# Loads of layers 1 to 3 placed by free slot, with plan durations from a trace

## The chip, the cores and the metric

The kernel runs on the 8 cores of one Trainium2 chip. Each core works on one batch element; the cores exchange nothing. A core has TensorE (PE) for matmuls, VectorE (DVE), ScalarE (ACT), GpSimd (POOL) and the sync engine (SP), which here issues nearly all DMAs. The engines run side by side, each through its own list of instructions in order, and wait for each other by semaphores. The time is that of the slowest core, in microseconds (us) of the device.

## What is computed

Four cross-attention layers follow each other. `x` is 8 x 112 x 320 (20 heads of 16), the context is 375 tokens of 512 for each batch element, and all four layers read the same context:

```python
x = _L0_xattn_ref(x, ctx_2048, ...)   # text, two sets of 4 small tokens, ip: four softmaxes, summed
x = _L1_xattn_ref(x, ctx_2048, ...)   # main tokens, and 8 tokens under a mask from boxes
x = _L2_xattn_ref(x, ctx_2048, ...)   # text and ip: two softmaxes, summed
x = _L3_xattn_ref(x, ctx_2048, ...)   # main tokens, and 4 tokens with a semantic term
# each layer, for each kind of token:
q, k, v = heads(x @ Wq), heads(ctx @ Wk), heads(ctx @ Wv)
out = softmax(q @ k.T * scale [+ mask or semantic term]) @ v
x = (sum of outs) @ Wo + bo + x
```

Queries need the x of the layer before; keys and values need only the context and the weights.

## The kernel before

Keys and values of a layer are made in *pieces*: K (keys of 128 channels, three to a layer), V and VT (values of 128 tokens, and of the text), X (rows of the small tokens), XT, VR, VW, G, I (smaller things made of them). Pieces go through two PSUM banks in one fixed sequence over all four layers (`PIECES`, line 95). Pieces of layer l + 1 fill TensorE while layer l is computed.

Weights of 128 x 4 x 320 numbers (655 KB, two DMAs each) lie in six slots (`LOADS`, lines 69 to 72, gives each weight its slot). A slot is loaded again when the last piece that reads its old weight is done. Six weights (`SPLIT`, line 77: L1_k, L1_v, L2_v, L2_vip, L3_k, L3_v) are split into a high and a low part before use: ScalarE copies the high part (step `wh`), GpSimd subtracts (step `wl`, line 1658). For the weights of values among them the slot is free after `wl` already. Slots: L2_k follows L1_k in slot 2, L2_kip follows L1_v in slot 3, L2_v and L2_vip follow S2_k and S2_v (slots 4 and 5), L3_k and L3_v follow S4_k and S4_v (slots 0 and 1). The S weights are those of small tokens; piece X of layer 1 reads all of S2 and S4.

A planner, run when the program is built, sets the order of the instructions of every engine. `make_plan` (line 266) adds steps with an engine, a duration, the steps that must come before, and, for a load, the time that its bytes take on the DMA engines. A step may belong to a chain: steps of one chain keep the order in which they were added. `Plan.order` (line 216) is a list scheduler: of the steps that can start at the earliest time, with 0.11 us of slack, it takes the one with the longest way to the end. The order on each engine is all that reaches the program; the waits are real semaphores. An engine whose next instruction must wait holds up all behind it.

All loads form one chain, `"load"`: for each layer from 1 on the query weights WQ (wait for the queries of the layer before), the layer's weights in the order of `LOADS`, then WO (waits for the output of the layer before). A load thus can't come before any load ahead of it in that line. Steps `kp` on SP, by DMAs within the core, pack the keys of layers 1 to 3 into the layout of the scores; they form their own chain.

Lines that the rows name: L707 weight loads, L718 WO, L757 WQ, L733, L739, L742 packing; L823 split pieces, L829, L834, L839, L844 plain key pieces, L855 piece X; L953 scores, L971 the maxima of each query on TensorE, L1001 scores again, with keys in rows; L1388 maxima on VectorE; L1159 copies on ScalarE, `parts<-weights` among them the step `wh`; L1658 the step `wl`.

Of the kernel before, what the change touches and what calls it, by code (L numbers as in the profile page):

```python
# [22 lines left out]
H, D = 20, 16  # L23
# [7 lines left out]
MAIN = [367, 367, 375, 371]  # L31
TWO = [True, False, True, False]
# [5 lines left out]
GROUPS, GH = 5, 4  # L38
# [139 lines left out]
def us_pe(columns, count=1, four=True):  # L178
    return count * (4 if four else 1) * max(columns, 64) / 2400 + PE_US


def us_half(columns, count=1):

    return count * max(columns, 256) / 2400 + PE_US

# [5 lines left out]
def us_dve(columns):  # L191
    return DVE_US + columns / 960
# [73 lines left out]
def make_plan():  # L266
# [9 lines left out]

    mb = 655360 / 330e3
    add("SP", "ctx", 0, 0, 1.3, [], 768000 / 330e3, "load")
    add("SP", "W", 0, "L0_kip", 1.3, [], mb, "load")
# [4 lines left out]
    for name in ("L0_v", "L0_vip", "S0_k", "S1_k"):  # L284
        add("SP", "W", 0, name, 1.1, [], mb, "load")
    add("SP", "ctx", 1, 0, 1.1, [], 768000 / 330e3, "load")

    def load_weight(name):
        before = slot_before(name)
        if only_split(before):  # L290
            last = ("wl", SPLIT.index(before), 0)
        else:
            p = last_user(before)
            last = ("kv",) + p_key(p, piece_parts(p) - 1)
        add("SP", "W", SMALL_LAYER.get(name[:2], int(name[1])), name, 1.1, [last], mb, "load")
        if name in SPLIT:
            s = SPLIT.index(name)
            p = parts_before(s)
            add("ACT", "wh", s, 0, us_act(NCK * C), [("W", int(name[1]), name), ("kv",) + p_key(p, piece_parts(p) - 1) if p else None])
            add("POOL", "wl", s, 0, us_pool(NCK * C), [("wh", s, 0)])  # L300
# [86 lines left out]
    def front(l):  # L387
        if l:
            add("SP", "WQ", l, 0, 0.7, [("Q", l - 1, 0)], 0.6 * mb, "load")
            names = [n for n, _ in LOADS if n.startswith(f"L{l}")] + SMALL_W[l]  # L390
            for name in names:
                load_weight(name)
            if l == 3:
                add("SP", "WU", l, 0, 0.7, [], 0.6 * mb, "load")
            add("SP", "WO", l, 0, 1.1, [("y", l - 1, GROUPS - 1)], 1.2 * mb, "load")
        if l == 3:
            add("POOL", "sqi", 3, 0, 0.3, [("ctx", 1, 0)])
        for p in layer_pieces(l):
            if p == ("V", 0, 0):
                load_weight("S0_v")  # L400
                load_weight("S1_v")
                add("SP", "WO", 0, 0, 1.1, [], 1.2 * mb, "load")
            piece(p)

    def back(l):
# [17 lines left out]
        for h in range(H):  # L423
            u, _ = pair_of(h)
            add("PE", "s", l, h, us_half(MAIN[l]),
                [("qc", l, h // GH), ("qd", l, h // GH), ("kcp", 0, u) if l == 0 else ("kp", l, 5 if h < 16 else 8),
                 ("mx", l, h - 2) if h > 1 else None])
            add("DVE", "mx", l, h, us_dve(MAIN[l]) + 0.1 * TWO[l], [("s", l, h)])
        for g in range(GROUPS):
# [27 lines left out]
            if l == 3:  # L457
# [7 lines left out]
                add(*("DVE", "zs") if g in SUM_ON_DVE else ("POOL", "zs"), l, g, 2 * (us_dve(448) if g in SUM_ON_DVE else us_pool(448)), [("z", l, 3 * g + 2)])  # L465
                add("PE", "N", l, g, 0.5, [("zs", l, g)])
        last_mx = ("mx", l, H - 1)
        if small:
            add("DVE", "s1", l, 0, 0.6 + 0.4 * (l == 1), [("sc", l, 0), past("mask", l, 0)]) if l < 3 else None
            if l == 3:  # L470
                add("PE", "H", l, 0, 0.5, [("oc", l, GROUPS - 1), last_mx])
                add("ACT", "root", l, 0, 1.6, [("ip", l, 0), ("e", l, CHUNKS - 1)])
# [1293 lines left out]
```

## Time and profile before

| | us |
|---|---|
| median of 3 runs (222.11 to 222.88) | 222.66 |
| the profiled execution | 221.87 |
| its span on the slowest core (cores 1 and 4) | 220.1 |
| its span on the fastest core (core 3) | 208.3 |
| TensorE busy on core 1 | 198.9 |
| VectorE, ScalarE, GpSimd busy on core 1 | 122.7, 107.3, 76.4 |

The span is the time from a core's first instruction to its last. The page of the profile cuts it into 40 slices of 5.5 us; there a digit is a share in tenths. The granted clock is the share of TensorE's full clock (2.4 GHz) that it was given; it is either full or half (1.2 GHz) at a time, so that a mean between tells how long it was at half. A busy time of TensorE says that it had something to do, not that it ran at its full clock.

### The profile page before, as it was taken

The numbers are of one execution on the slowest core, as the hardware profiler recorded it, in microseconds if no ns is written. First come the engines' busy times: TensorE is split into PE (matmuls) and PEld (weight loads), VectorE is DVE, ScalarE is ACT, GpSimd is POOL, SyncE is SP. The second block draws the span as 40 slices with busy tenths as digits, with TensorE's granted clock in tenths as the row PEclk, the third lists the DMA queues.
The fourth block names the chain that finished last, engine by engine and source line by source line (L and its number), as shares of the span: only waits on it lengthen the run. The fifth ranks groups of instructions, "written<-read, shape, count | busy, mean of one in ns | idle before, by whom it ended". The sixth has DMA issues, their size and how long they took to land.

```text
span 220.1 us, 4734 instructions; the slowest of 8 cores (208.3 to 220.1 us)
## 1 busy us (share of the span) xinstructions
PE 198.9 (90%) x1738; PEld 166.5 (76%) x1738; DVE 122.7 (56%) x329; ACT 107.3 (49%) x259; POOL 76.4 (35%) x114
## 2 busy tenths in 40 slices
PE   7639999989999995899699997999999899999982
PEld 6338777569879963688589986888989788778871
DVE  6261426587956235159914157495424746599862
ACT  2001584487841176456510378676126885645430
POOL 9990041065760003236200008265000189852000
PEclk9857999999999999589859998899999999999997
DMA  6999577798045189500551692006750000000000
GB/s 159 266 275 310 195 159 262 207 239 273 5 107 139 34 241 283 192 3 0 118 98 36 172 306 109 3 3 135 113 166 0 0 3 0 4 1 3 0 0 26
DMA packets 12242, 25.56 MB, mean 116 GB/s; under 512 B 2320, under 2 KB 3772, under 8 KB 12220
## 3 DMA queue, kind: packets, MB, share of 16 engines
q1 hardware_dynamic: 12060, 25.24, 41.5%
q8 instruction: 14, 0.23, 0.4%
q0 software_dynamic: 160, 0.02, 0.1%
q14 instruction: 8, 0.07, 0.1%
HBM read 20.72 MB, written 0.14 MB: 95 GB/s over the span
## 4 chain that ended last, share of the span: by engine, by line
PE 64%; DMA 12%; DVE 12%; ACT 4%; issue 4%; SPq 2%; DVEq 0%; ACTq 0%
PE pieces L823 11%; DMA weights<-in_L_k 8%; PE scores_t L1001 6%; PE pieces L1096 6%; PE scores L953 5%; DMA weights<-in_L_kip 5%; PE pieces L850 4%; PE misc L891 4%; PE o_acc L1022 3%; PE pieces L839 3%; PE pieces L829 3%; PE scores L1044 3%; DVE neg_max L1388 2%; ACT q_packed L1159 2%; PE scores_t L1044 2%
## 5 line engine op out<-in xcount | busy, mean ns | idle before, releaser
L1388 DVE TENSOR_REDUCE neg_max<-scores 112x1 fp32r<-112x77 f32 (+2 forms) x120 | 43.1, 407 | 28.2 <-PE scores L953 27.4
L1250 ACT ACTIVATE probs<-scores_t 128x448 f32<-128x448 f32 (+3 forms) x60 | 31.6, 538 | 15.6 <-PE scores_t L1001 15.2
L1658 POOL TENSOR_TENSOR parts<-weights,parts 128x1280 fp32r<-128x1280 f32 x6 | 17.5, 2918 | 41.8 <-ACT parts L1159 41.8
L953 PE MATMUL scores<-k_packed,q_packed 114*112 114x368 f32 (+2 forms) x80 | 28.8, 393 | 2.0 <-DVE neg_max L1388 1.8
L1001 PE MATMUL scores_t<-q_packed,k_packed 114*128 114x224 f32 (+3 forms) x120 | 24.0, 299 | 1.0 <-ACT q_packed L1159 0.9
L1001 PEld LDWEIGHTS scores_t<-q_packed,k_packed 114*128 114x128 f32 (+3 forms) x120 | 19.3, 194 | 5.2 <-issue 3.8
L632 POOL TENSOR_TENSOR parts<-probs,parts 128x448 fp32r<-128x448 f32 (+1 forms) x12 | 13.8, 1162 | 22.7 <-ACT parts L1159 22.6
L1096 PE MATMUL pieces<-parts,gram 128*128 128x448 f32 (+2 forms) x90 | 21.3, 374 | 0.1
L823 PE MATMUL pieces<-parts,ctx_parts 128*128 128x320 f32 (+4 forms) x120 | 20.6, 317 | 0.0
L953 PEld LDWEIGHTS scores<-k_packed,q_packed 114*112 114x112 f32 x80 | 14.1, 183 | 7.7 <-issue 4.7
L839 PE MATMUL pieces<-ctx,weights 128*128 128x290 f32 (+1 forms) x32 | 13.6, 564 | 5.6 <-DMA weights<-in_L_kip 3.5
L823 PEld LDWEIGHTS pieces<-parts,ctx_parts 128*128 128x128 f32 (+4 forms) x120 | 17.5, 181 | 0.3 <-issue 0.3
L1096 PEld LDWEIGHTS pieces<-parts,gram 128*128 128x128 f32 (+2 forms) x90 | 15.5, 183 | 2.6 <-issue 0.7
L1159 ACT ACTIVATE q_packed<-scores_t 50x224 fp32r<-50x224 f32 x40 | 14.1, 352 | 4.5 <-PE scores_t L905 3.2
L1159 ACT ACTIVATE q_packed<-misc 2x224 fp32r<-2x224 f32 x40 | 13.9, 347 | 4.6 <-PE misc L971 3.6
L1022 PE MATMUL o_acc<-probs,v 128*21 128x112 f32 (+3 forms) x480 | 15.5, 262 | 0.3 <-ACT o_raw L1159 0.2
L839 PEld LDWEIGHTS pieces<-ctx,weights 128*128 128x128 f32 x32 | 7.5, 258 | 8.0 <-issue 7.0
L1502 DVE TENSOR_TENSOR weights<-pieces,probs 128x448 f32<-128x448 f32 (+1 forms) x15 | 9.2, 620 | 7.5 <-PE pieces L1096 4.8
L1022 PEld LDWEIGHTS o_acc<-probs,v 128*21 128x21 f32 (+3 forms) x480 | 11.5, 102 | 1.8 <-issue 0.8
L1159 ACT ACTIVATE k_parts<-pieces 128x376 fp32r<-128x376 f32 (+1 forms) x12 | 5.1, 427 | 15.7 <-PE pieces L844 11.5
L1159 ACT ACTIVATE v<-pieces 128x320 f32<-128x320 f32 (+5 forms) x13 | 5.2, 400 | 15.5 <-PE pieces L823 12.8
L1159 ACT ACTIVATE o_raw<-o_acc 128x224 f32<-128x224 f32 (+1 forms) x20 | 6.1, 305 | 13.0 <-PE o_acc L1022 13.0
(173 smaller groups left out, 376.8 us busy)
## 6 DMA issues: line engine op xcount, KB each, us to landing
k_packed<-k_parts SPq DMA_DIRECT2D x18, 188.0 KB, 4.1
weights<-in_L_k SPq DMA_DIRECT2D x8, 320.0 KB, 6.9
weights<-in_L_v SPq DMA_DIRECT2D x8, 320.0 KB, 7.7
weights<-in_S_k SPq DMA_DIRECT2D x8, 320.0 KB, 8.4
weights<-in_S_v SPq DMA_DIRECT2D x8, 320.0 KB, 6.7
wq<-in_L_q SPq DMA_DIRECT2D x4, 480.0 KB, 8.7
wo<-in_L_o SPq DMA_DIRECT2D x4, 480.0 KB, 4.9
ctx<-in_ctx SPq DMA_DIRECT2D x4, 375.0 KB, 8.8
```

Source lines behind the costliest of these rows:

```text
L632: e.tensor_tensor(PTS[0:r, g % 2, 1, i, :], PT[(GROUPS * 3 + g) % 3][0:r, i, :], PTS[0:r, g % 2, 0, i, :], ALU.subtract).then_inc(p_low[g ...
L823: last = mm(out, left, right, start=(k == 0 and n == 0), stop=(k == NCK - 1 and n == 2))
L839: last = mm(dst[:, t0:m], w[:, k, 128 * i:128 * i + 128], ct[:, k, t0:m], start=(k == 0), stop=(k == NCK - 1))
L953: mm(SB_[0:SQ, h % 2, 0:n], QP[0:XROWS, u, half, :], KP[l % 2][0:XROWS, u, 0:n], start=True, stop=True).then_inc(s_ready, 1)
L1001: last = mm(dst[:, t, :, :], KP[l % 2][0:XROWS, 2 * g + t, 128 * c:128 * c + r], QP[0:XROWS, 2 * g + t, :, :], start=True, stop=True)
L1022: last = mm(OT[32 * j:32 * j + VW, lo:lo + SQ], VA[l % 2][0:r, c, GH * g + j, :], PT[G % 3][0:r, c, j * SQ:(j + 1) * SQ], start=(c == 0), ...
L1044: last = mm(out_bank(l, t)[:, 0:SQ], wide(WOF, g, t), OTN[:, g, :], start=(g == 0), stop=(g == GROUPS - 1 and l < 3))
L1096: last = mm(KVB[0:r, k % 2, 0:GH * SQ], GM[0:rj, a, at:at + r], PTS[0:rj, g % 2, b, j, :], start=(j == 0 and n == 0), stop=(j == i and n = ...
L1159: return nc.scalar.activation(dst, src, ACT.Copy, scale=scale)
L1250: nc.scalar.activation(PT[G % 3][0:r, c, :], ST[0:r, n % 2, 0:GH * SQ], ACT.Exp, scale=SCALE).then_inc(exp_done, 1)
L1388: last = v.tensor_reduce(MX[:, h // GH, h % 2, h % GH // 2, s:s + 1], SB_[0:SQ, h % 2, t0:t1], AX.X, ALU.max, negate=True)
L1658: g_.tensor_tensor(WS[:, l % 2, 1, :, :], W[:, SLOT[SPLIT[l]], :, :], WS[:, l % 2, 0, :, :], ALU.subtract).then_inc(w_low, 1)
```

## The change

The first eleven loads and WO of layer 0 stay in the chain `"load"`. Each later weight gets a chain of its own, and so do WQ, WO and WU (a plain copy of layer 3's output weights): the planner may place each where what it waits for is done. WU gets a step to come after, the split of L3_k. The durations of the plan change: transfers are reckoned at 270 in place of 330 GB/s, four-pass and two-pass matmuls by new formulas, the maxima of 20 heads (`mx`) with 0.65 or 0.54 us each in place of 0.445 + 0.1 or 0.445, steps `N` and `H` with 0.8 and 0.9. Nothing that is computed changes, and no DMA or instruction is added or taken away; only orders do.

```diff
--- before.py
+++ after.py
@@ -176,12 +176,12 @@
 
 
 def us_pe(columns, count=1, four=True):
-    return count * (4 if four else 1) * max(columns, 64) / 2400 + PE_US
+    return count * 2 * max(0.112, 0.00084 * columns) if four else count * columns / 2400 + PE_US
 
 
 def us_half(columns, count=1):
 
-    return count * max(columns, 256) / 2400 + PE_US
+    return count * max(0.11, 0.000457 * columns)
 
 
 def us_act(columns):
@@ -274,8 +274,8 @@
         return max([k for k in range(l) if SMALL[k]], default=None)
 
 
-    mb = 655360 / 330e3
-    add("SP", "ctx", 0, 0, 1.3, [], 768000 / 330e3, "load")
+    mb = 655360 / 270e3
+    add("SP", "ctx", 0, 0, 1.3, [], 768000 / 270e3, "load")
     add("SP", "W", 0, "L0_kip", 1.3, [], mb, "load")
     add("SP", "const", 0, 0, 0.65, [], 0.2, "load")
     add("SP", "W", 0, "L0_k", 1.1, [], mb, "load")
@@ -283,7 +283,7 @@
     add("SP", "WQ", 0, 0, 0.65, [], 0.6 * mb, "load")
     for name in ("L0_v", "L0_vip", "S0_k", "S1_k"):
         add("SP", "W", 0, name, 1.1, [], mb, "load")
-    add("SP", "ctx", 1, 0, 1.1, [], 768000 / 330e3, "load")
+    add("SP", "ctx", 1, 0, 1.1, [], 768000 / 270e3, "load")
 
     def load_weight(name):
         before = slot_before(name)
@@ -292,7 +292,7 @@
         else:
             p = last_user(before)
             last = ("kv",) + p_key(p, piece_parts(p) - 1)
-        add("SP", "W", SMALL_LAYER.get(name[:2], int(name[1])), name, 1.1, [last], mb, "load")
+        add("SP", "W", SMALL_LAYER.get(name[:2], int(name[1])), name, 1.1, [last], mb, name)
         if name in SPLIT:
             s = SPLIT.index(name)
             p = parts_before(s)
@@ -386,13 +386,13 @@
 
     def front(l):
         if l:
-            add("SP", "WQ", l, 0, 0.7, [("Q", l - 1, 0)], 0.6 * mb, "load")
+            add("SP", "WQ", l, 0, 0.7, [("Q", l - 1, 0)], 0.6 * mb, "WQ")
             names = [n for n, _ in LOADS if n.startswith(f"L{l}")] + SMALL_W[l]
             for name in names:
                 load_weight(name)
             if l == 3:
-                add("SP", "WU", l, 0, 0.7, [], 0.6 * mb, "load")
-            add("SP", "WO", l, 0, 1.1, [("y", l - 1, GROUPS - 1)], 1.2 * mb, "load")
+                add("SP", "WU", l, 0, 0.7, [("wl", SPLIT.index("L3_k"), 0)], 0.6 * mb, "WU")
+            add("SP", "WO", l, 0, 1.1, [("y", l - 1, GROUPS - 1)], 1.2 * mb, "WO")
         if l == 3:
             add("POOL", "sqi", 3, 0, 0.3, [("ctx", 1, 0)])
         for p in layer_pieces(l):
@@ -425,7 +425,7 @@
             add("PE", "s", l, h, us_half(MAIN[l]),
                 [("qc", l, h // GH), ("qd", l, h // GH), ("kcp", 0, u) if l == 0 else ("kp", l, 5 if h < 16 else 8),
                  ("mx", l, h - 2) if h > 1 else None])
-            add("DVE", "mx", l, h, us_dve(MAIN[l]) + 0.1 * TWO[l], [("s", l, h)])
+            add("DVE", "mx", l, h, 0.65 if TWO[l] else 0.54, [("s", l, h)])
         for g in range(GROUPS):
             if g == 3 and small:
                 add("PE", "SS", l, 0, 0.35, [("kb", l, 0), ("mc", l, 2), ("md", l, 2), ("qf", l, 0)])
@@ -463,12 +463,12 @@
                                                                      ("z", l, k - 2) if k > 1 else ("kc", len(PIECES) - 1, 0)])
                     add("DVE", "z", l, k, us_dve(448), [("g", l, k), ("N", l, g - 2) if g > 1 else None])
                 add(*("DVE", "zs") if g in SUM_ON_DVE else ("POOL", "zs"), l, g, 2 * (us_dve(448) if g in SUM_ON_DVE else us_pool(448)), [("z", l, 3 * g + 2)])
-                add("PE", "N", l, g, 0.5, [("zs", l, g)])
+                add("PE", "N", l, g, 0.8, [("zs", l, g)])
         last_mx = ("mx", l, H - 1)
         if small:
             add("DVE", "s1", l, 0, 0.6 + 0.4 * (l == 1), [("sc", l, 0), past("mask", l, 0)]) if l < 3 else None
             if l == 3:
-                add("PE", "H", l, 0, 0.5, [("oc", l, GROUPS - 1), last_mx])
+                add("PE", "H", l, 0, 0.9, [("oc", l, GROUPS - 1), last_mx])
                 add("ACT", "root", l, 0, 1.6, [("ip", l, 0), ("e", l, CHUNKS - 1)])
                 add("DVE", "ip2", l, 0, 0.3, [("root", l, 0)])
                 add("DVE", "n1", l, 0, 0.4, [("H", l, 0), ("N", l, GROUPS - 1), ("sc", l, 0), ("ip2", l, 0)])
```

## Rows read from the trace of the kernel before

**Rows 1.** The page's 40 slices: granted clock in tenths, GB/s moved, core 1.

```profile
PEclk9857999999999999589859998899999999999997
...
GB/s 159 266 275 310 195 159 262 207 239 273 5 107 139 34 241 283 192 3 0 118 98 36 172 306 109 3 3 135 113 166 0 0 3 0 4 1 3 0 0 26
```

**Rows 2.** Spans and mean granted clock of cores 1 to 5.

```profile
core 1: 220.1 us, clock 0.933
core 2: 217.9 us, clock 0.940
core 3: 208.3 us, clock 0.977
core 4: 220.1 us, clock 0.923
core 5: 216.9 us, clock 0.935
```

**Rows 3.** Cores 1 to 5: window, busy us by engine, granted clock, DMA share, GB/s.

```profile
82.00:143.00 61.00, 54.52 (x466) 46.41 (x469) 32.30 (x88) 31.83 (x77) 15.86 (x15) 0.86 0.42 121
...
82.00:143.00 61.00, 55.86 (x500) 47.77 (x499) 35.48 (x97) 34.90 (x85) 17.26 (x19) 0.89 0.42 125
...
82.00:143.00 61.00, 57.23 (x622) 49.53 (x625) 38.93 (x107) 37.16 (x87) 21.91 (x29) 1.00 0.41 112
...
82.00:143.00 61.00, 55.01 (x458) 47.15 (x460) 31.78 (x87) 31.24 (x73) 15.72 (x15) 0.83 0.42 121
...
82.00:143.00 61.00, 56.57 (x526) 48.75 (x527) 35.52 (x100) 33.73 (x79) 18.19 (x20) 0.89 0.36 103
```

**Rows 4.** The same for a window within it, cores 1, 2 and 5.

```profile
99.00:121.00 22.00, 20.33 (x213) 17.12 (x213) 13.54 (x30) 8.23 (x22) 4.64 (x5) 0.84 0.30 63
...
99.00:121.00 22.00, 20.44 (x208) 17.69 (x208) 12.91 (x30) 7.90 (x21) 4.21 (x5) 0.92 0.36 65
...
99.00:121.00 22.00, 20.34 (x180) 17.82 (x172) 9.38 (x27) 5.90 (x16) 1.27 (x3) 0.77 0.40 98
```

**Rows 5.** TensorE's timeline, core 1: start, us, line, tiles, count [idle before, releaser].

```profile
38.71 1.28 PE L855 MATMUL pieces<-weights,ctx 128*32 128x320 f32 x16
...
88.84 2.32 PE L839 MATMUL pieces<-ctx,weights 128*128 128x298 f32 x4 [3.03 <-DMA weights<-in_L_kip]
...
106.69 0.33 PE L971 MATMUL misc<-ident_r,neg_max 112*66 112x112 f32 x2 [1.56 <-DVE neg_max L1388]
...
120.25 1.98 PE L823 MATMUL pieces<-parts,ctx_parts 128*77 128x320 f32 x12
...
123.99 2.01 PE L823 MATMUL pieces<-parts,ctx_parts 128*128 128x320 f32 x12
...
129.70 1.10 PE L823 MATMUL pieces<-parts,ctx_parts 128*119 128x320 f32 x6
...
136.35 2.06 PE L823 MATMUL pieces<-ctx_parts,parts 128*128 128x372 f32 x6
```

**Rows 6.** The sync queue's timeline, core 1: DMA issues, start and us.

```profile
25.21 2.37 SPq L707 DMA_DIRECT2D weights<-in_S_v  x4
...
60.48 1.52 SPq L733 DMA_DIRECT2D k_packed<-segments  x2
...
76.98 1.25 SPq L707 DMA_DIRECT2D weights<-in_L_k  x2
78.27 1.02 SPq L707 DMA_DIRECT2D weights<-in_L_kip  x2
80.07 1.15 SPq L707 DMA_DIRECT2D weights<-in_L_v  x2
...
125.00 0.90 SPq L707 DMA_DIRECT2D weights<-in_L_k  x2
```

**Rows 7.** GpSimd's timeline, core 1: the split of L1_v.

```profile
54.32 2.95 POOL L1658 TENSOR_TENSOR parts<-weights,parts 128x1280 fp32r<-128x1280 f32 x1
```

**Rows 8.** ScalarE's timeline, core 1: the high part of L2_v.

```profile
90.56 1.27 ACT L1159 ACTIVATE parts<-weights 128x1280 fp32r<-128x1280 f32 x1 [3.71 <-DMA weights<-in_L_v]
```

## The prediction, before any run of the change

> **What bounds the kernel now.** I read the spans of the eight cores first, then one window of all cores, then TensorE's timeline of the slowest core with the releasers of its waits, and last the queues that these waits lead to. The metric is the slowest core: cores 1 and 4 end at 220.1 us, core 3 at 208.3 us, with the same program and the same amount of data [rows 2]. So some 12 us are lost on the slow cores that the program does not need. The slices of the granted clock say where to look: full from 22 us on, then falls to 0.5 near 88 and 110 us and a small one near 135 us, and full again to the end [rows 1].
>
> In the window from 82 to 143 us TensorE's idle time is the window less its busy time, and the clock's loss is at most the window times (1 - granted clock). Core 1: 61 - 54.52 = 6.5 idle, 0.14 x 61 = 8.5 of clock, together 15.0. In the same way core 2 gives 11.9, core 3 3.8, core 4 16.4, core 5 11.1 [rows 3]. Take these from the spans [rows 2]: 205.1, 206.1, 204.5, 203.7, 205.8 us; the three cores not shown fall into the same 2.4 us. What sets the slow cores apart is idle time and half clock in this one stretch.
>
> Three things happen in it on core 1. TensorE waits 3.03 us for the load of L2_kip and starts the keys of layer 2 at 88.84 [rows 5]; the clock is then 0.5 [rows 1]. Near 106.7 it waits 1.56 us for VectorE's maxima [rows 5], no load at all, and the clock falls again. The keys of layer 3 begin only at 136.35, since L3_k was issued at 125.00 [rows 5, 6] and had to be split into two parts after landing. Beside this ScalarE stands 3.71 us for L2_v [rows 8].
>
> **The change part by part.**
>
> *Loads of layer 2.* L2_kip goes into the slot of L1_v, which is free when GpSimd has split L1_v: 54.32 + 2.95 = 57.3 us [rows 7]. It was issued at 78.27, behind the packing of the keys, the output weights and the query weights in one line [rows 6]. The sync queue issues nothing until 60.48 [rows 6], so the load can leave at 57.3, some 21 us earlier, and passes all the packing transfers. From its issue to its use it took 88.84 - 78.27 = 10.6 us [rows 5, 6]; from 57.3 on that ends at 68, and the first key piece comes at 85.8 at the earliest, where TensorE now begins to wait (88.84 - 3.03). The two issues cost about 1.0 us of the sync queue [rows 6], before 60.48, where it is idle: nothing. If that cover were gone, packing would start 1.0 us later. L2_k (slot of L1_k, free when the last keys of layer 1 are done, inside the packing) can hardly pass the packing steps, which the plan holds more urgent: it leaves at 75 to 77 us as now, and it is needed only for the third part of the first key piece. L2_v and L2_vip wait for the small tokens of layer 1 and leave at 80.07 either way [rows 6]; but 0.66 MB (L2_kip) to 1.3 MB (L2_k too) less stands ahead of them, at 283 GB/s [rows 1] 2.3 to 4.6 us. ScalarE's wait of 3.71 shrinks to between 0 and 1.4 us, and it ends before TensorE needs those values.
>
> The Trainium skill, "DMA: Bandwidth & Descriptors", section "Queues, rings and completion order", says that each DMA engine takes the descriptors of one ring in order. By it L2_v gains the full 2.3 us or more; and a load that is issued early holds up what is issued behind it, which speaks against this change at the packing. If engines shared their time between all that is issued instead, L2_v would gain nothing from the order, and rival B's price would hold.
>
> *Loads of layer 3.* Their slots are freed by the same small tokens, at about 80 us, while L3_k was issued at 125.00 [rows 6]. They now leave at 82 to 85 us, behind L2_vip. What remains is the split of L3_k, whose place is free once the text values of layer 2 are made, within the row at 120.25. So the keys of layer 3 can follow the values of layer 2, which end at 129.70 + 1.10 = 130.8, rather than begin at 136.35 [rows 5]. I don't price this wait by itself: the sum below takes the whole loss of the window and gives back what no load causes.
>
> *The first layer.* WO of layer 0 stays in the fixed line and so moves ahead of S0_v and S1_v, which were issued at 25.21 [rows 6]; the query weights of layer 1 may too. That is up to 1.3 MB more ahead, 4.6 us by the rate above. But the slices at 22 to 33 us show 195 and 159 GB/s beside neighbours of 310 and 262 [rows 1], so the same bytes fit into what is free there, and the first reader is at 38.71 [rows 5]. I take 0; the bounds are 0 and 2 us. WU gets a dependency in the plan alone; its reader comes long after: 0.
>
> *New durations.* Every order is worked out anew. The maxima were planned at 0.445 and 0.547 us and are now at 0.54 and 0.65, 2 us more for 20 heads of a layer, which is the kind of error behind the wait at 106.69. What a new order is worth no row shows. At best it removes core 3's idle time, 3.8 [rows 3], at worst it makes one wait like that for L2_kip, 3.0 [rows 5]. I take 0, as the old order left at most 3.8 us on a core without load trouble.
>
> **The sum.** Without idle time and clock falls in this window the slowest core is core 2 with 206.1. Idle time that no load causes stays: 22 - 20.33 = 1.7 us between 99 and 121 us on core 1, 1.6 and 1.7 on cores 2 and 5 [rows 4]. 206.1 + 1.7 = 207.8. A clock fall follows that idle time on seven of eight cores: (1 - clock) x 22 gives 1.8 us (core 2 and three others), 3.5 (core 1), 5.1 (core 5 and core 4), 0 on core 3 alone [rows 3, 4]. It falls differently on every core, so I let the slowest have the middle size: 207.8 + 3.5 = 211.3. The span gains 220.1 - 211.3 = 8.8 us. The profiled execution took 221.87, 1.8 more than its span, and the median of the runs is 222.66; 222.66 - 8.8 = 213.9. With falls of 1.8 to 5.1 and nothing else it is 212.2 to 215.5.
>
> **The rivals.**
>
> A: the clock fall of layer 1 goes as well. For it: core 3 has the least idle time and no fall at all [rows 3]; VectorE's work would no longer pile up behind a late key load. Against it: on core 1 the wait before the fall is VectorE's, not a load's [rows 5]. 220.1 - 207.8 = 12.3, so 210.4.
>
> The Trainium skill, "TensorE: Matmul & The Clock Gate", section "HAM oscillation", blames waits for DMA ahead of the matmuls for the return to half clock (1.2 of 2.4 GHz). By that rule alone the falls go with the waits and A is the time. The fall at 110 us, behind a wait for VectorE, does not fit it.
>
> B: one load is still waited for. L2_v's landing is as late as now (three more loads stand right behind it), ScalarE stands 3.7 us [rows 8], layer 1's exponentials stand behind that wait in its queue, and TensorE behind those. 213.9 + 3.7 = 217.6. Against it: fewer bytes ahead.
>
> C: slower. Key and value pieces are what fills TensorE while a layer ends and the next queries are made: at 120.25 and 123.99 value pieces run there for 1.98 + 2.01 = 4.0 us [rows 5]. If earlier loads let the plan use up these pieces sooner, they are missing there: 4.0 us idle and a clock fall of 3.5, 7.5 for each end of a layer. It decides from 8.8 us on, so from the second such end: 222.66 - 8.8 + 15.0 = 228.9. For it: the plan takes any ready piece when nothing more urgent is ready. Against it: the pieces keep their fixed sequence, and layer 3's gram pieces still follow the values.
>
> D: the queue's order hardly changes, because the packing is held more urgent than every load: 222.7. Against it: at 57.3 us nothing else is ready.
>
> **How the numbers follow.** Forecast 213.9: 0.52; A 0.18; B 0.18; C 0.07; D 0.05. A run-to-run difference below about 0.3% (0.7 us) can't be told from none. Faster by more: forecast, A and B, 0.88; within: D, 0.05; slower: C, 0.07. The range reaches from A less most of what a better order may bring (210.4 - 2.9) to B and a little of the cost of a worse order (217.6 + 0.9): 207.5 to 218.5. C, D and the tails, about 0.2, are left out.
>
> **What would show it.** L2_kip issued before 60 us and no wait for it before the first key piece of layer 2: right. L3_k and L3_v issued before 90 us and no gap near 131 to 136 us: right. Cores closer together than 11.8 us: the window was the cause. A gap of TensorE at the end of a layer, while the next layer's queries are made: C. ScalarE waiting over 3 us for L2_v: B. The prediction is wrong if the waits go and the slowest core still ends above 217 us, for then the idle time was needed elsewhere.

## The result, and the profile after

The changed kernel takes 216.49 us in the median (214.53 to 219.49, six runs) against 222.77 for the kernel before on the same chip: a ratio of 0.969, 95% interval 0.961 to 0.977. The forecast was 213.9 us, the range 207.5 to 218.5. Ratios and intervals, here and below, use only executions within 1.5% of the quickest of the same kernel in which the cores of neither die lagged at a lower clock; the medians in us are of all executions. The profiled execution took 214.53 us, 1.8 more than its span of 212.7 us; the forecast had 211.3 for the span.

The spans of cores 1 to 5 after, which answer to [rows 2]:

```profile
core 1: 212.2 us, clock 0.945
core 2: 211.2 us, clock 0.962
core 3: 212.7 us, clock 0.946
core 4: 212.3 us, clock 0.946
core 5: 212.2 us, clock 0.946
```

Cores 1, 2, 4 and 5 gained 4.7 to 7.9 us, and core 3, the quick one of before, lost 4.4. All eight now end between 208.1 and 212.7, 4.6 us apart instead of 11.8. Which core is the quick one changes from one execution to the next, so it is the spread that counts: 3.2 to 5.9 us in the executions of the change that the ratio uses, 6.4 to 15.3 in those of the kernel before beside the experiments. So something that only some cores paid is gone, and something that all pay has come in. The page's slices of the granted clock (core 3) say where, beside [rows 1]:

```profile
PEclk9857999999997999999999999999999699999697
```

The falls near 88, 110 and 135 us are gone. New ones stand at 64 to 69 us (a slice is 5.3 us wide), at 165 to 170 us, and, with the end of the program, from 197 us on. The windows of core 1 after (window, its length, busy us by engine, granted clock, DMA share, GB/s):

```profile
0.00:82.00 82.00, 73.73 (x607) 59.37 (x607) 42.89 (x121) 34.99 (x84) 33.34 (x65) 0.92 0.68 199
82.00:143.00 61.00, 60.52 (x634) 53.10 (x633) 39.20 (x113) 39.23 (x96) 20.86 (x27) 1.00 0.51 134
143.00:180.00 37.00, 34.72 (x265) 29.44 (x263) 18.65 (x46) 21.24 (x54) 14.10 (x16) 0.95 0.07 23
180.00:213.00 33.00, 26.32 (x239) 22.48 (x238) 20.24 (x52) 11.88 (x25) 7.95 (x8) 0.90 0.02 6
```

and of core 1 before, for the windows that [rows 3] does not have:

```profile
0.00:82.00 82.00, 73.92 (x614) 58.70 (x615) 42.15 (x123) 35.93 (x88) 33.41 (x65) 0.94 0.68 191
...
143.00:180.00 37.00, 36.44 (x356) 32.04 (x345) 21.51 (x55) 21.63 (x58) 10.97 (x20) 1.00 0.29 63
180.00:221.00 41.00, 34.08 (x317) 29.34 (x315) 26.73 (x65) 17.92 (x39) 16.12 (x15) 0.96 0.02 5
```

Read idle time (length less TensorE's busy time, the last window only up to the span's end) and the clock's loss (length times what is missing to 1.00) in each:

| window on core 1 | before: idle + clock | after: idle + clock | difference |
|---|---|---|---|
| 0 to 82 us | 8.1 + 4.9 | 8.3 + 6.6 | +1.9 |
| 82 to 143 us | 6.5 + 8.5 | 0.5 + 0.0 | -14.5 |
| 143 to 180 us | 0.6 + 0.0 | 2.3 + 1.9 | +3.6 |
| 180 us to the end | 6.0 + 1.6 | 5.9 + 3.3 | +1.6 |

The sum, -7.4 us, is about the 7.9 us by which this core's span fell (220.1 to 212.2). Of the 15.0 us in the window that the prediction was about, it left 1.7 of idle time and 3.5 of clock, a gain of 9.8 on this core; the window gave 14.5, nearly all there was, and half of that came back elsewhere. The loads did what was said of them, as the sync queue of core 1 shows (DMA issues, start and us; compare [rows 6]):

```profile
59.58 0.80 SPq L707 DMA_DIRECT2D weights<-in_L_kip  x2
...
81.34 0.80 SPq L707 DMA_DIRECT2D weights<-in_L_v  x2
82.19 1.23 SPq L707 DMA_DIRECT2D weights<-in_L_vip  x2
83.47 1.47 SPq L707 DMA_DIRECT2D weights<-in_L_k  x2
84.98 1.46 SPq L707 DMA_DIRECT2D weights<-in_L_v  x2
```

L2_kip leaves at 59.58 instead of 78.27, the keys of layer 3 at 83.47 instead of 125.00. TensorE's waits of core 1 that are new (timeline; the bracket has the idle time before and what ended it):

```profile
61.68 0.39 PE L1078 MATMUL misc<-constants,small_probs 112*80 112x112 f32 x2 [1.55 <-DVE small_probs L1494]
...
158.37 0.57 PE L953 MATMUL scores<-k_packed,q_packed 114*112 114x372 f32 x2 [0.77 <-ACT q_packed L1159]
...
162.47 0.68 PE L1001 MATMUL scores_t<-q_packed,k_packed 114*128 114x224 f32 x4 [0.46 <-ACT q_packed L1159]
...
165.45 1.49 PE L1096 MATMUL pieces<-parts,gram 128*128 128x448 f32 x3 [0.62 <-POOL parts L632]
...
194.97 0.92 PE L1107 MATMUL o_acc<-ones,weights 128*112 128x1 f32 x8 [0.94 <-ACT o_raw L1159]
```

One near 61 us, a row of small ones where layer 3 begins, one near 195 us; the clock falls stand behind each of the three.

**A VectorE instruction stretched to ten times its length.** What keeps VectorE late near 61 us is on its own timeline and on GpSimd's. VectorE, core 1 after:

```profile
56.70 2.98 DVE L1402 TENSOR_TENSOR sums_inv<-sums 128x112 f32<-128x112 f32 x1
...
62.45 0.28 DVE L1402 TENSOR_TENSOR sums_inv<-sums 128x112 f32<-128x112 f32 x1
...
97.42 0.38 DVE L1454 TENSOR_TENSOR small_scores<-small_scores,box_mask 112x160 f32<-112x160 f32 x1
```

GpSimd, core 1 after:

```profile
56.61 2.94 POOL L1658 TENSOR_TENSOR parts<-weights,parts 128x1280 fp32r<-128x1280 f32 x1
```

The product of two sums (L1402) takes 2.98 us the one time and 0.28 the other. The long one starts 0.1 us behind GpSimd's split of a weight and ends 0.1 us behind its end (59.68 and 59.55). The same picture is in the kernel before, at another place. VectorE and GpSimd, core 1 before:

```profile
99.78 2.85 DVE L1454 TENSOR_TENSOR small_scores<-small_scores,box_mask 112x160 f32<-112x160 f32 x1
```

```profile
99.54 2.91 POOL L1658 TENSOR_TENSOR parts<-weights,parts 128x1280 fp32r<-128x1280 f32 x1 [1.66 <-ACT parts L1159]
```

The add of the box mask (L1454) takes 2.85 us there and 0.38 after. It does so on all eight cores of before, and it sits right ahead of the wait of 1.56 us for VectorE's maxima in [rows 5], which the prediction put down to a plan that took the maxima for too short.

### The profile page after: what moved, and what is told of

The parts are those of the page before. It is cut to its first block, busy times and chain, and to the rows that moved or that the text cites. A ratio compares the mean times of both kernels' runs of the same rounds, so it can differ in the third digit from the quotient of the medians.

```text
span 212.7 us, 4735 instructions; the slowest of 8 cores (208.1 to 212.7 us)
## 1 busy us (share of the span) xinstructions
PE 195.8 (92%) x1738; PEld 164.8 (77%) x1738; DVE 120.6 (57%) x329; ACT 107.4 (50%) x259; POOL 76.2 (36%) x114
## 4 chain that ended last, share of the span: by engine, by line
PE 76%; DVE 9%; ACT 5%; DMA 4%; issue 2%; SPq 1%; POOL 1%; DVEq 0%; ACTq 0%
PE pieces L823 12%; PE pieces L1096 10%; PE scores L953 7%; PE scores_t L1001 6%; PE o_acc L1022 5%; DMA weights<-in_L_k 4%; PE misc L891 4%; PE pieces L850 4%; PE pieces L839 3%; PE scores L1044 3%; PE pieces L829 3%; ACT q_packed L1159 2%; PE pieces L855 2%; PE pieces L844 2%; DVE sums_inv L1402 2%
## 5 line engine op out<-in xcount | busy, mean ns | idle before, releaser
L953 PE MATMUL scores<-k_packed,q_packed 114*112 114x368 f32 (+2 forms) x80 | 26.5, 372 | 1.7 <-ACT q_packed L1159 0.8
L1001 PE MATMUL scores_t<-q_packed,k_packed 114*128 114x224 f32 (+3 forms) x120 | 23.5, 293 | 0.9 <-ACT q_packed L1159 0.6
L1096 PE MATMUL pieces<-parts,gram 128*128 128x448 f32 (+2 forms) x90 | 23.3, 401 | 0.6 <-POOL parts L632 0.6
L1001 PEld LDWEIGHTS scores_t<-q_packed,k_packed 114*128 114x128 f32 (+3 forms) x120 | 18.3, 186 | 4.9 <-issue 2.6
L1096 PEld LDWEIGHTS pieces<-parts,gram 128*128 128x128 f32 (+2 forms) x90 | 17.1, 202 | 3.1 <-POOL parts L632 0.9
L1022 PE MATMUL o_acc<-probs,v 128*21 128x112 f32 (+3 forms) x480 | 16.5, 273 | 0.0
L839 PE MATMUL pieces<-ctx,weights 128*128 128x290 f32 (+1 forms) x32 | 11.5, 491 | 3.0 <-issue 1.6
L1022 PEld LDWEIGHTS o_acc<-probs,v 128*21 128x21 f32 (+3 forms) x480 | 12.1, 106 | 2.0 <-issue 1.5
L1608 POOL TENSOR_TENSOR small_k_heads<-small_k,constants 128x128 f32<-128x128 f32 (+3 forms) x6 | 1.7, 302 | 28.8 <-ACT small_v L1159 18.3
```

The source lines that it names most:

```text
L839: last = mm(dst[:, t0:m], w[:, k, 128 * i:128 * i + 128], ct[:, k, t0:m], start=(k == 0), stop=(k == NCK - 1))
L953: mm(SB_[0:SQ, h % 2, 0:n], QP[0:XROWS, u, half, :], KP[l % 2][0:XROWS, u, 0:n], start=True, stop=True).then_inc(s_ready, 1)
L1001: last = mm(dst[:, t, :, :], KP[l % 2][0:XROWS, 2 * g + t, 128 * c:128 * c + r], QP[0:XROWS, 2 * g + t, :, :], start=True, stop=True)
L1022: last = mm(OT[32 * j:32 * j + VW, lo:lo + SQ], VA[l % 2][0:r, c, GH * g + j, :], PT[G % 3][0:r, c, j * SQ:(j + 1) * SQ], start=(c == 0), ...
L1096: last = mm(KVB[0:r, k % 2, 0:GH * SQ], GM[0:rj, a, at:at + r], PTS[0:rj, g % 2, b, j, :], start=(j == 0 and n == 0), stop=(j == i and n = ...
```

## The experiments

The first four runs separate the two halves of the change and try one new loss; the next four test the stretched instruction and the other load; the last four look for what the new durations cost.

**Loads alone.** The chains of the change, the durations of before. Five lines with durations are put back, and the rate of the transfers; one of the five:

```diff
-            add("DVE", "mx", l, h, 0.65 if TWO[l] else 0.54, [("s", l, h)])
+            add("DVE", "mx", l, h, us_dve(MAIN[l]) + 0.1 * TWO[l], [("s", l, h)])
```

> The loads get their own chains as in the change, the plan keeps its old durations (the sync queue's order comes out the same as in the changed kernel, only the compute engines' orders differ). Theory L, the places of the loads bring the gain and the durations little: ratio to the kernel before 0.965 to 0.975 (215 to 217 us), no wait for L2_kip, no late keys of layer 3, but VectorE's wait of about 1.6 us in layer 1 is still there. Theory P, the places of the loads remove only the waits for loads, and the window from 82 to 143 us came out clean because of the new durations: idle time of 1.5 to 2 us and half clock stay in it on most cores, ratio 0.98 to 0.985 (218 to 219.5 us).

Measured: 215.2 us (median of six) beside 221.4 of before. The six lie at 210.9, 214.4 to 216.7 and 234.0 us, too scattered for a ratio with an interval. From 99 to 143 us TensorE is idle 0.3 us on every core, as in the changed kernel, and the wait near 61 us is not there: 0.0 to 0.3 us idle in 60 to 82 us on all cores. What is left is in 82 to 99 us, where three cores wait 1.3 to 1.7 us behind ScalarE, which waits for L2_v. So the clean window comes with the loads, and the wait at 61 us does not.

**Durations alone.** The fixed line of before, the new durations (the same lines the other way round).

> The plan gets the new durations, all loads stay in one fixed line. Theory L: the wait for L2_kip (about 3 us) and its half clock stay, ratio 0.99 to 1.005 (221 to 224 us). Theory P: VectorE's wait in layer 1 goes with the true costs of the maxima, ratio 0.98 to 0.99 (218 to 220.5 us); in either case the waits of TensorE near 61 and 160 to 166 us that the changed kernel shows are there as well if the durations cause them, and absent if the loads do.

Measured: 222.69 us, ratio 1.005 (1.001 to 1.009). Its core 1, TensorE and then VectorE:

```profile
62.65 0.39 PE L1078 MATMUL misc<-constants,small_probs 112*80 112x112 f32 x2 [1.82 <-DVE small_probs L1494]
...
89.89 1.56 PE L839 MATMUL pieces<-ctx,weights 128*128 128x298 f32 x4
...
100.35 0.42 PE L953 MATMUL scores<-k_packed,q_packed 114*112 114x368 f32 x1 [1.81 <-DVE neg_max L1388]
...
133.97 1.17 PE L1001 MATMUL scores_t<-q_packed,k_packed 114*128 114x224 f32 x4 [2.66 <-ACT q_packed L1159]
```

```profile
57.08 3.57 DVE L1402 TENSOR_TENSOR sums_inv<-sums 128x112 f32<-128x112 f32 x1
...
96.88 2.97 DVE L1448 TENSOR_TENSOR small_exp<-small_scores,small_max 112x160 f32<-112x160 f32 x1
```

The forecast of the first theory, 0.99 to 1.005, was met, but not by its reason. TensorE's wait for L2_kip is gone on all eight cores, although the load leaves no earlier (80.58 us on core 1): scores now stand ahead of the first key piece, which begins at 87.9 to 90.9 us without a wait. In its place the new order brings three meetings of VectorE with GpSimd's split, on every core: L1402 as in the changed kernel, with the wait near 61 us behind it, L1448 with TensorE's wait near 100 us behind it, and L1494 (3.01 us, with 0.4 to 1.1 us idle behind it). The keys of layer 3 are late as before: ScalarE waits 2.68 us for L3_k on core 1, and TensorE 2.66 behind it. What is gained at the load is lost at the meetings. The small waits of the changed kernel where layer 3 begins are not there.

**One load alone.** Only L2_kip gets a chain of its own:

```diff
-        add("SP", "W", SMALL_LAYER.get(name[:2], int(name[1])), name, 1.1, [last], mb, "load")
+        add("SP", "W", SMALL_LAYER.get(name[:2], int(name[1])), name, 1.1, [last], mb, name if name == "L2_kip" else "load")
```

> The kernel before with one load, L2_kip, taken out of the line. Theory L: the wait of 3.03 us and the half clock right behind it go on the slow cores, 3 to 6 us off (ratio 0.973 to 0.987), and the late keys of layer 3 stay. Rival: the wait moves to L2_k or L2_v, the next loads in the same line, and the time stays within 0.7 us.

Measured: 214.84 us, ratio 0.965 (0.957 to 0.974), all of the change's gain. Core 1, the window of the first two falls:

```profile
82.00:121.00 39.00, 37.91 (x370) 33.14 (x370) 22.38 (x64) 22.22 (x56) 9.32 (x11) 1.00 0.41 107
```

1.1 us idle and no clock loss, where this core had 4.9 and 6.9 before. Three of the other cores keep one fall (0.96). The wait for VectorE near 107 us went with the load, although it was no wait for a load. The orders that the two plans write say why: with L2_kip out of the line, L2_vip is expected earlier, and GpSimd's split of L2_vip moves from behind the spreading of layer 3's small keys to ahead of it, right behind the split of L2_v. It no longer starts together with L1454. The keys of layer 3 stay late, as expected (1.0 to 3.4 us idle in 121 to 143 us), and there a split meets L1402, 2.1 to 2.5 us long on every core.

**Gram pieces held back.** In the changed kernel, layer 3's gram pieces may only follow its queries, so that they fill the end of the program:

```diff
+            if kind == "G":
+                after.append(("Q", 3, 0))
```

> The changed kernel with the gram pieces held in the plan until the queries of layer 3 are made (a step that they must come after; nothing else is edited). Theory F, in the changed kernel the pieces that fill TensorE are used up before layer 3 begins, hence its idle time of about 2.3 us and half clock between 157 and 170 us: both go, ratio 0.955 to 0.962 (2 to 3 us below the changed kernel). Rival: the idle time only moves ahead of the queries of layer 3 and the time stays that of the changed kernel, 0.969.

Measured: 216.73 us, ratio 0.975 (0.964 to 0.986). Idle time in 160 to 180 us falls from 1.3 to 0.9 and the clock is full there, but 143 to 160 us now has 2.6 us idle and a clock of 0.80 to 0.81 on all cores. The loss only moved: in the 10 us ahead of layer 3's queries TensorE is now idle 2.6 us where the change has 0.2, in the 10 us from their start on 0.0 where the change has 1.0 to 1.4.

**GpSimd's split in four, no load moved.** The kernel before with one edit:

```diff
-                    g_.tensor_tensor(WS[:, l % 2, 1, :, :], W[:, SLOT[SPLIT[l]], :, :], WS[:, l % 2, 0, :, :], ALU.subtract).then_inc(w_low, 1)
+                    for k in range(NCK):
+                        last = g_.tensor_tensor(WS[:, l % 2, 1, k, :], W[:, SLOT[SPLIT[l]], k, :], WS[:, l % 2, 0, k, :], ALU.subtract)
+                    last.then_inc(w_low, 1)
```

> No load is moved; only GpSimd's split of a weight (2.9 us in one instruction) is cut into five, the order is that of the kernel before. Theory S: in the kernel before, VectorE's add for the small tokens of layer 1 (L1454, 2.85 us instead of 0.37) stood while GpSimd split L2_kip (2.91 us, same begin and end), and that is what TensorE's wait of 1.56 us near 107 us came from. Then L1454 falls to at most 1.2 us here, the wait near 107 us goes on most cores and with it that clock fall (1.8 to 3.5 us), while the wait of 3.0 us for L2_kip stays: about 222.7 - 1.6 - 2.5 = 218.6, and 222 at most. Rival: the wait is one of VectorE's order (maxima planned too short); L1454 may shorten, the wait near 107 us stays over 1 us and the time stays at 222.7 (or rises by the fixed cost of four more instructions per split).

Two slips stand in that text: NCK is four, not five, and the weight that is split there is L2_vip; L2_kip is never split. Measured: 219.05 us, ratio 0.984 (0.974 to 0.993). Its core 1, VectorE, GpSimd, and the window of the wait:

```profile
99.26 0.81 DVE L1454 TENSOR_TENSOR small_scores<-small_scores,box_mask 112x160 f32<-112x160 f32 x1
```

```profile
99.01 3.52 POOL L1659 TENSOR_TENSOR parts<-weights,parts 128x320 fp32r<-128x320 f32 x4 [1.66 <-ACT parts L1159]
```

```profile
99.00:121.00 22.00, 21.50 (x234) 19.26 (x227) 12.08 (x32) 9.25 (x24) 5.17 (x8) 1.00 0.37 97
```

L1454 now waits for one part and not for four; 0.5 us idle and a full clock in 99 to 121 us, on all eight cores, where [rows 4] has 1.6 to 1.7 us and clocks of 0.77 to 0.92. The wait for L2_kip stays (1.3 to 3.7 us idle in 82 to 99 us). So the second clock fall of before was the price of two engines meeting, and not of a wrong duration for the maxima. The Trainium skill, "SBUF — State Buffer", section "Who interferes with whom", says that a VectorE instruction with two inputs in SBUF contends with a GpSimd instruction that reads SBUF, that the port pair they share is an exclusive lock, and that the order of issue decides which of them is blocked. The two pairs of rows (near 57 and 100 us) agree: in each, the later one ends 0.1 to 0.2 us behind the earlier one (99.78 + 2.85 = 102.63 against 99.54 + 2.91 = 102.45), and with a quarter of the instruction to wait for, 0.44 of the 2.48 us of stretch remain (0.81 and 2.85 less 0.37).

**The same cut in the changed kernel.**

> The changed kernel with the same cut of GpSimd's split into five. Theory S: VectorE's product L1402 (2.97 us instead of 0.27 at 57.1 us in the changed kernel, while GpSimd's split runs from 57.0 to 60.0) falls to at most 1.0 us, TensorE's wait of 1.56 us near 61 us goes, and so do the half-clock microseconds that follow it (62 to 68 us, up to 3): 216.5 - 2 to 4.5 = 212 to 214.5. Rival (the new durations' order alone makes that wait): the wait near 61 us stays, 216.5.

Measured: 218.36 us, ratio 0.980 (0.970 to 0.991): no gain over the change. The first half held: L1402 falls to 0.92 us, and 60 to 82 us has 0.1 to 0.3 us idle and full clock on all cores. But now five cores lose in the stretch behind. Core 0, ScalarE and then TensorE:

```profile
90.13 1.27 ACT L1159 ACTIVATE parts<-weights 128x1280 fp32r<-128x1280 f32 x1 [4.47 <-DMA weights<-in_L_v]
```

```profile
92.20 0.77 PE L1001 MATMUL scores_t<-q_packed,k_packed 114*128 114x224 f32 x2 [3.38 <-ACT q_packed L1159]
```

This is rival B of the prediction: ScalarE stands for L2_v, layer 1's exponentials stand behind it, and TensorE behind those; on five cores ScalarE waits 3.4 to 4.9 us and TensorE 2.3 to 3.9.

**The cut with the loads alone.** The durations of before, the loads of the change, the split in four.

> The queue places of the change, the durations of before, and GpSimd's split cut into five. There was no wait near 61 us without the new durations, so the cut has nothing to take away there. Theory: as with the loads alone, 215 (213 to 216). If the cut by itself brings something beyond the collisions seen, it comes out below 213; if it makes GpSimd the late one, above 216.5.

Measured: 217.09 us, ratio 0.977 (0.969 to 0.985), nothing gained by the cut where there was no meeting to break. ScalarE's wait for L2_v is 0.9 to 2.6 us on seven cores.

**Layer 3's loads alone.** The kernel before with L3_k and L3_v on chains of their own.

```diff
+        add("SP", "W", SMALL_LAYER.get(name[:2], int(name[1])), name, 1.1, [last], mb, name if name in ("L3_k", "L3_v") else "load")
```

> The kernel before with only L3_k and L3_v placed by their own slots; L2_kip stays where it was, the durations too. Theory L: the wait ahead of layer 3's keys (121 to 143 us: idle 1.1 to 3.8, clock 1.8 to 3.5 on the slow cores) goes, the wait for L2_kip and the clock falls near 90 and 110 us stay: 222.7 - 2 to 5 = 217.5 to 220.5. Rival (L2_kip alone carries the change, as the run with it alone at 0.9653 suggests, and layer 3's load is hidden): within 0.5% of before, 221.6 to 223.8.

Measured: 222.80 us, ratio 1.002 (0.997 to 1.007). Two windows of its core 2:

```profile
121.00:143.00 22.00, 22.00 (x212) 20.16 (x211) 12.65 (x42) 15.42 (x35) 6.97 (x5) 1.00 0.42 124
143.00:180.00 37.00, 35.71 (x315) 30.80 (x314) 20.12 (x51) 20.02 (x54) 9.05 (x18) 0.86 0.19 41
```

The wait ahead of layer 3's keys is gone on all eight cores (22.00 of 22.00 busy), and the time is the same. The pieces that start earlier are then missing behind the queries of layer 3: 143 to 180 us has 1.3 to 1.7 us idle on this and the other cores, 0.6 on core 1 before; in the 10 us from the start of these queries it is 1.0 to 1.3 on all cores, and 0.0 before.

**L2_v ahead of the output and query weights.** The cut kernels with one more edit, once with all new durations, once with those of before:

```diff
-            add("SP", "WQ", l, 0, 0.7, [("Q", l - 1, 0)], 0.6 * mb, "WQ")
+            add("SP", "WQ", l, 0, 0.7, [("Q", l - 1, 0), ("W", 2, "L2_v") if l == 2 else None], 0.6 * mb, "WQ")
-            add("SP", "WO", l, 0, 1.1, [("y", l - 1, GROUPS - 1)], 1.2 * mb, "WO")
+            add("SP", "WO", l, 0, 1.1, [("y", l - 1, GROUPS - 1), ("W", 2, "L2_v") if l == 1 else None], 1.2 * mb, "WO")
```

> The changed kernel with GpSimd's split cut into four (the texts of the three runs before that say five; NCK is 4) and the output weights of layer 1 and the query weights of layer 2 held behind L2_v in the queue. Theory T (one bytes queue): ScalarE's wait for L2_v near 86 to 90 us (3.4 to 4.9 us on five cores with the cut alone) came from these 0.8 to 1.0 MB ahead of it; it falls below 1 us on all cores, TensorE's wait of 2.3 to 3.9 us in 82 to 99 us goes and so does the half clock behind it (1.7 to 3.4): 218.4 - 4 = 214.4, range 212 to 216. Rival (the transfers share the engines, the place in the queue does not matter): ScalarE waits over 3 us on about half of the cores still, 218. A second rival: the held loads are late themselves: TensorE waits for WO or WQ near 110 to 120 us.

> Places of the loads as in the change, durations of before, GpSimd's split cut into four, output weights of layer 1 and query weights of layer 2 behind L2_v. Theory: with the cut alone 217.1, with idle time in 82 to 99 us of 0.2 to 2.1 and a clock fall on half of the cores; without them 213 to 215. If the loss of this kernel lies at the start of layer 3 and in the last windows (idle 2.4 to 3.4 in 180 to 205, clock 3.4 to 5.2 in 160 to 180 on four cores), it stays at 217.

Measured: 217.35 us, ratio 0.974 (0.969 to 0.979) with the new durations; 212.87 us, ratio 0.951 (0.945 to 0.958) with those of before, the first version whose interval lies wholly below that of the change. In both the wait for L2_v is down (at most 1.7 and 2.4 us) and 82 to 99 us has at most 0.5 and 1.7 us idle; two windows of core 0 with the new durations:

```profile
82.00:99.00 17.00, 16.66 (x170) 13.79 (x169) 12.71 (x32) 13.20 (x35) 10.28 (x17) 1.00 0.78 233
143.00:160.00 17.00, 13.36 (x132) 12.43 (x130) 6.83 (x19) 6.10 (x21) 2.41 (x6) 1.00 0.15 49
```

and one with those of before:

```profile
143.00:160.00 17.00, 15.61 (x108) 13.16 (x106) 9.10 (x22) 8.45 (x27) 0.12 (x1) 1.00 0.15 48
```

The new durations cost 4.5 us here. With them go the 3.6 us idle against 1.4 where layer 3 begins, and a lower clock behind it: 0.86 against 0.95 in 143 to 180 us on this core. With the durations of before, L2_v's place is all that differs between 0.977 (the cut with the loads alone) and 0.951, and the intervals do not meet. Whether the cut is needed beside it was not tried.

**Which durations.** The best kernel so far with the longer maxima only, and with TensorE's new durations only:

```diff
-            add("DVE", "mx", l, h, us_dve(MAIN[l]) + 0.1 * TWO[l], [("s", l, h)])
+            add("DVE", "mx", l, h, 0.65 if TWO[l] else 0.54, [("s", l, h)])
```

> The best kernel so far (loads placed as in the change, durations of before, split cut into four, L2_v ahead of the output and query weights; 212.87) with only the longer maxima (0.54 and 0.65) put into the plan. Behind the queries of layer 3 the order now has one value piece left where it had four, and none with all new durations (217.35). Theory F (pieces left decide): with one left TensorE is idle 2 to 3.5 us in 143 to 160 us (0.8 to 1.4 with four, 3.0 to 3.8 with none) and a clock fall follows near 160 to 180: 215.5 to 217. Rival (the maxima's durations are the good part of the new ones, and TensorE's the bad): 212 to 213.5.

```diff
-                add("PE", "N", l, g, 0.5, [("zs", l, g)])
+                add("PE", "N", l, g, 0.8, [("zs", l, g)])
...
-                add("PE", "H", l, 0, 0.5, [("oc", l, GROUPS - 1), last_mx])
+                add("PE", "H", l, 0, 0.9, [("oc", l, GROUPS - 1), last_mx])
...
-    return count * max(columns, 256) / 2400 + PE_US
+    return count * max(0.11, 0.000457 * columns)
...
-    return count * (4 if four else 1) * max(columns, 64) / 2400 + PE_US
+    return count * 2 * max(0.112, 0.00084 * columns) if four else count * columns / 2400 + PE_US
```

> The same kernel with only TensorE's new durations (projections, scores, and the two 0.8 and 0.9 us steps) in the plan, maxima and transfer rate as before. Five value pieces are left behind the queries of layer 3. Theory F: idle time in 143 to 160 us of at most 1.4, as with four left, and 212 to 214. Rival (TensorE's longer durations, not the pieces left, cost the 4.5 us): 215.5 to 217.5.

Measured: 218.16 us, ratio 0.985 (0.980 to 0.990) with the maxima; 211.12 us, ratio 0.953 (0.948 to 0.958) with TensorE's. Core 3 of the first:

```profile
143.00:160.00 17.00, 14.93 (x139) 13.68 (x138) 7.04 (x19) 6.85 (x22) 2.53 (x7) 0.99 0.15 49
160.00:180.00 20.00, 19.96 (x114) 16.83 (x114) 11.62 (x25) 13.57 (x31) 11.81 (x11) 0.75 0.00 1
```

Core 3 of the second:

```profile
143.00:160.00 17.00, 15.99 (x115) 13.99 (x114) 9.52 (x24) 8.11 (x27) 0.00 (x0) 0.99 0.16 48
```

The maxima's durations are the costly ones, though they are the truer ones (in the kernel before a maximum of 367 numbers takes 0.54 us, the two of a split head 0.46 and 0.23). What the plans leave for TensorE behind layer 3's queries are parts of that layer's last pieces, G, I and VW; no value piece is among them. Their count, beside TensorE's idle time in the 10 us ahead of these queries and in the 10 us from their start on (smallest and largest of eight cores):

| kernel | parts left | idle ahead | idle behind |
|---|---|---|---|
| before | 8 | 0.0 | 0.0 |
| durations alone | 7 | 0.0 | 0.0 |
| the change, gram pieces held back | 7 | 2.6 | 0.0 |
| best, TensorE's durations new | 5 | 0.0 | 1.0 |
| best, durations of before | 4 | 0.0 | 1.3 |
| layer 3's loads alone | 4 | 0.0 | 1.0 to 1.3 |
| the change | 3 | 0.2 | 1.0 to 1.4 |
| best, maxima new | 1 | 0.3 | 1.8 to 2.3 |
| best, all durations new | 0 | 1.9 | 1.7 to 2.3 |

With fewer parts left there is more idle time behind the queries, and the run with the gram pieces held back fills that place and empties the one ahead of it. A likely reading is that with longer maxima the plan sees more room beside them and puts pieces there, which are then used up when layer 2 ends; this was not tried by itself, and it takes the early loads as well, as the new durations alone leave seven parts. The order by parts is not the order by time, though: the kernel with one part left is no faster than the one with none, and has more idle time in 180 to 205 us (2.1 to 2.6 against 1.3 on most cores).

## Why the prediction was right or wrong

- **What bounds the kernel: right.** The idle time and half clock of 82 to 143 us set the slow cores apart. With both gone, the cores end within 4.6 us (3.2 to 5.9 over the executions).
- **L2_kip: right in mechanism and place.** It leaves at 59.58 us (predicted from 57.3), the wait of 3.03 us is gone, and the packing is not late. Alone it gives the whole gain (0.965). An earlier load is not the only way to lose the wait, though: with the new durations alone it went too, at no gain.
- **"Idle time that no load causes stays", 1.7 us, and a fall of 3.5: wrong, and this was the step that failed in the window.** Both went (0.4 us idle, clock 1.00 in 99 to 121 us on all cores). The row that decided it was on VectorE's timeline, a few rows ahead of the maxima: an add of 2.85 us that should take 0.37. The wait came from VectorE meeting GpSimd's split; the run with the split in four removed it with no load moved. Rival A's outcome came true for the window, but not by its reason: the load and the meeting went together since the order of the splits hung on the load's place in the line.
- **Layer 3's loads: mechanism right, price wrong.** They leave at 83 to 85 us and the gap is gone; alone they are worth nothing (1.002), as the pieces only move their gap behind.
- **"New durations: I take 0": wrong.** The bounds were -3.8 to +3.0. They brought the meeting near 61 us (1.55 us and the half clock behind it: 3.5 us more in 60 to 82 us on core 1). On the kernel before they took a load wait away and brought three meetings, 0.5% slower in all. With the split cut and L2_v ahead they cost 4.5 us (217.35 against 212.87), which shows as idle time and half clock around layer 3's queries. In the change itself their share is not settled: the loads alone had 215.2 beside 216.5, on another chip and within the scatter of the runs.
- **Rival C** was given 7.5 us for each layer's end and decided from the second. It came true at one end, where layer 3 begins, at half that size (3.6 us on core 1): eight parts of pieces are left there before, four with the loads alone, three in the change.
- **Rival B: near.** ScalarE's wait for L2_v was forecast at 0 to 1.4 us; it is 0 to 2.2 in the change, behind which TensorE loses 1.1 us on core 0. As soon as the wait near 61 us goes, B is there in full on five cores, 3.4 to 4.9 us. The ring order of the Trainium skill ("DMA: Bandwidth & Descriptors", "Queues, rings and completion order") agrees with the test of it: with the output and query weights (800 and 480 KB by the list of DMAs) behind L2_v instead of ahead, the wait fell to at most 1.7 us.
- **The first layer: right at 0.** WO and WQ moved ahead, and 22 to 60 us has 0.8 us idle on core 1 as against 1.0.
- **The clock.** The rule weighed under rival A (the Trainium skill, "TensorE: Matmul & The Clock Gate", "HAM oscillation") names waits for DMA. The rows after show falls behind waits for VectorE (61 us) and ScalarE (195 us) too, so here the measurement decides: a wait is to be priced with its fall whoever ends it.

So the time came near by two misses of opposite sign, which is luck. On core 1 the window gave 14.5 us instead of 9.8, and 7.1 came back elsewhere where 0 was taken: 2.4 us worse than forecast for this core by the table, 1.9 by its span (212.2 against 220.1 - 9.8 = 210.3). The forecast was for the slowest core, 211.3, and that ended at 212.7, 1.4 us later. The rest of the 2.6 us between 213.9 and 216.49 is that the profiled execution was the quickest of the six runs, not one near the median as before. The best version (211.1 to 212.9 us) keeps the loads' places of the change, has the maxima's durations of before, cuts the split and sends L2_v ahead.

## What to carry to other kernels

When an engine is late for no reason that a releaser names, list its instructions by duration and look for one that takes far longer than its twin; then look at the other engine's row at the same begin and end. A gain that is read from one window has to be carried on to the end: the filler that a clean window uses is missing later, so count what is left behind it. Truer durations for a greedy plan are a new order, not a better one; price them by what they move, or try them alone.

## What the chip showed beyond expectation

- Four short VectorE instructions (L1402, L1448, L1454, L1494; some 0.3 to 0.4 us elsewhere) stretched to as much as 3.58 us beside GpSimd's subtraction of 2.9 us. With the subtraction in four parts of 0.87 us each they took at most 1.05 us, but for one case. The four parts together take 3.3 to 3.5 us instead of 2.9.
- The blocked instruction does not always get in where one GpSimd instruction ends and the next begins. The 3.57 us (durations alone, core 1) are longer than the split. GpSimd's rows there:

```profile
56.75 0.88 POOL L1622 TENSOR_TENSOR small_v_out<-small_v_heads,constants 80x160 f32<-80x160 f32 x2
57.59 2.93 POOL L1658 TENSOR_TENSOR parts<-weights,parts 128x1280 fp32r<-128x1280 f32 x1
```

  L1402 began at 57.08, beside the instructions before the split, and ended at 60.65, just behind the split's end at 60.52. With the cut it got in behind the first part. The one case is the cut change with L2_v ahead: on cores 2, 4 and 6 L1454 began while the second part ran and ended only behind the fourth. Core 2, VectorE and GpSimd:

```profile
92.72 2.19 DVE L1454 TENSOR_TENSOR small_scores<-small_scores,box_mask 112x160 f32<-112x160 f32 x1
```

```profile
91.38 3.35 POOL L1659 TENSOR_TENSOR parts<-weights,parts 128x320 fp32r<-128x320 f32 x4
```

  On core 1 of the same execution it began in the second part too, and took 0.76 us. What tells the cases apart was not tried.
- The same idle time does not always bring the same clock fall. In 60 to 75 us of the changed kernel, cores 1 and 2 have the same 1.8 us idle, and the clock is 0.89 on the one and 1.00 on the other:

```profile
60.00:75.00 15.00, 13.18 (x122) 11.48 (x121) 8.47 (x21) 2.54 (x7) 3.27 (x8) 0.89 0.56 142
...
60.00:75.00 15.00, 13.16 (x136) 12.02 (x135) 8.65 (x21) 2.85 (x7) 3.30 (x8) 1.00 0.58 144
```

  What decides it was not tried.
